# Loading a second stage's first operands under the tail of the first, on one Trainium2 core

## The chip, the cores and the metric

The kernel runs on one core of one Trainium2 chip. The core's engines each run their own stream of instructions and meet through semaphores: TensorE (PE) multiplies matrices, VectorE (DVE) and ScalarE (ACT) work element by element and read TensorE's results, GpSimd (POOL) works element by element on tiles of the on-chip memory, and SyncE (SP) in this kernel only issues transfers and raises semaphores. The metric is the time of one execution on the device in microseconds (us).

## The reference

The input x is 2 x 1024 tokens of 128 features. The output is x plus two branches, both computed from it.

```python
x = L0_attn_x
xn = _layernorm(x, axis=-1)
x = x + _L0_attn_ref(xn, ...) + _L0_ffn_ref(xn, ...)
```

The first branch is an attention with 16 heads of 8 features, in which each row of scores keeps only its largest 716 of 1024 entries (the others are set to -10000 ahead of the softmax).

```python
scores = jnp.einsum('bhqd,bhkd->bhqk', q, k) * D ** (-0.5)
topk_vals, topk_idx = jax.lax.top_k(scores, k_top)
sparse = jnp.full_like(scores, NEG_FILL)
sparse = sparse.at[bi, hi, ti, topk_idx].set(topk_vals)
attn = jax.nn.softmax(sparse, axis=-1)
```

The second branch is a transformer of 6 layers. Each has an attention with 16 heads of 64 features, in which a window of 32 tokens sees itself and the window before, and a gated MLP; both read a stream in which half of the features are shifted by one token. q and k are scaled to length one, multiplied by learnt scales and rotated by tables that depend on the position.

```python
for i in range(DEPTH):
    x = attn_layer(shift_tokens(x), Wqkv[i], q_scale[i], k_scale[i], Wo[i]) + x
    x = ffn_layer(shift_tokens(x), ln_g[i], ln_b[i], W1[i], b1[i], W2[i], b2[i]) + x
```

## The kernel before

The program is five parts, one behind the other: `front` (layer norm, the projections of the first branch), `topk_attention`, `repair` (redoes marked rows; none is marked here), `local_transformer` and `join` (output projection, the sum, the stores). Each is a block of its own, in which every engine has one list of instructions, written out in the code in the order in which that engine runs it; a block ends when all engines have come to its end. Nothing but semaphores orders the engines inside a block.

`topk_attention` needs q and k in three bfloat16 parts each (`q_parts`, `k_parts`, 12 KB per partition each). For each of 32 groups (2 batches x 16 heads) SyncE copies slices of these parts into one of four slots of `q_stack` and `k_stack`, 18 transfers a group (L675, L676), each of which raises the slot's semaphore `s_qk` by 16. SyncE runs up to four groups ahead of the arithmetic. The parts are not read once the last group's stacks are made.

`local_transformer` works on tiles of 128 tokens, 16 tiles a layer, 96 in all, in a software pipeline over pairs of tiles. A prologue fills the pipeline, then pairs follow in a loop. What matters here is the prologue:

- SyncE issues the rotary tables and the masks (L1077, L1078, semaphore `s_fix`), raises twelve semaphores that serve as credits, then issues the three thirds of layer 0's `w_qkv`, the scales, `w_o` and the MLP's weights (`prologue`), and then waits for the memsets before it copies windows of v.
- GpSimd clears `k_tt`, `v_tok` and `stream_b` (L1171 to L1173, semaphore `s_const`), waits for the tables and scales and forms `rotary_scaled`, the rotary tables times the layer's scales, in four products (L1218, `s_rot`).
- VectorE turns the masks into `masks_added`, copies the identity to bfloat16, fills a small vector, then waits for `s_const` and `s_rot`; then follows tile 0's chain: q rotated (`q_cos`, `q_sin`, `q_rotated`: L1590, L1594, L1604), sums of squares, reciprocal norms in small Newton steps, k normed (L1653), then tile 1.
- ScalarE waits for the memsets and VectorE's constants, writes the empty window ahead of tile 0's k (`halo`, L1471), copies two shifted tiles of the stream into `x_tile` (`stage`, L1462), and squares q and k out of TensorE's results (`squares`, L1483).
- TensorE waits for `w_o`, then projects q, k and v of tile 0 and 1 (L1248, L1259).

Of the kernel before, what the change touches and what calls it, by code (L numbers as in the profile page):

```python
# [11 lines left out]
BF16 = mybir.dt.bfloat16  # L12
# [4 lines left out]
ds = bass.ds  # L17
# [263 lines left out]
def topk_attention(nc, ctx, M):  # L281
# [26 lines left out]
    with ExitStack() as own:  # L308
# [340 lines left out]
        with nc.Block() as block:  # L649
# [13 lines left out]
            @block.sync  # L663
            def _(sp):
                def stacks(n):
                    b, h = n // HEADS, n % HEADS
                    if n % HEADS == 0:
                        sp.wait_ge(M["parts"], 4 * (b + 1))
                    if n >= SLOTS:
                        sp.wait_ge(s_st, 2 * QT * (n - SLOTS + 1))  # L670
                    head, tokens, ready = slice(HD * h, HD * (h + 1)), slice(T * b, T * (b + 1)), s_qk[n % SLOTS]
                    for i in range(SPLIT):
                        for k in range(SPLIT):
                            row = HD * (SPLIT * i + k)
                            sp.dma_start(qs[row:row + HD, n % SLOTS, :], M["q_parts"][head, i, tokens]).then_inc(ready, 16)  # L675
                            sp.dma_start(ks[row:row + HD, n % SLOTS, :], M["k_parts"][head, k, tokens]).then_inc(ready, 16)  # L676

                for n in range(GROUPS):
                    stacks(n)

# [205 lines left out]
def local_transformer(nc, ctx, A, M):  # L886
# [8 lines left out]
    with ExitStack() as own:  # L895
# [5 lines left out]
        w_qkv = sb("w_qkv", [P, 3 * INNER])  # L901
# [5 lines left out]
        scales = sb("qk_scales", [P, 4, BD])  # L907
        V_SLOTS = 4
        rot = sb("rotary", [P, 4, QT, BD])
        rot_l = sb("rotary_scaled", [P, 4, QT, BD])  # L910
        mask = sb("masks", [P, QT, 2 * WIN])
# [32 lines left out]
        s_fix = sem("b_constants")  # L944
        s_const = sem("b_memsets")
        s_wq = (sem("b_w_q"), sem("b_w_k"))
        s_wv = sem("b_w_v")
        s_wo = sem("b_w_o")
        s_wf = sem("b_w_mlp")
        s_sc = sem("b_scales")  # L950
# [122 lines left out]
        with nc.Block() as block:  # L1073

            @block.sync
            def _(sp):
                sp.dma_start(rot[:], A["b_rot"]).then_inc(s_fix, 16)  # L1077
                sp.dma_start(mask[:], A["b_mask"]).then_inc(s_fix, 16)  # L1078

# [43 lines left out]
                def prologue():  # L1123
                    for i in range(2):
                        weights_qk(0, i)
                    weights_v(0)
                    weights_scales(0)
                    weights_out(0)
                    weights_mlp(0)
                    sp.wait_ge(s_const, 3)  # L1130
                    v_windows(0, 0)
                    v_windows(0, 1)
# [37 lines left out]
            def _(pool):  # L1170
                nc.gpsimd.memset(k_t[:], 0.0).then_inc(s_const, 1)  # L1171
                nc.gpsimd.memset(vt[:], 0.0).then_inc(s_const, 1)
                nc.gpsimd.memset(xb[:], 0.0).then_inc(s_const, 1)  # L1173
                pool.wait_ge(s_fix, 32)
                pool.wait_ge(s_const, 3)
# [39 lines left out]
                def prologue():  # L1215
                    pool.wait_ge(s_sc, 16)
                    for i in range(4):
                        nc.gpsimd.tensor_tensor(rot_l[:, i], rot[:, i], scales[:, i:i + 1, :].to_broadcast([P, QT, BD]),  # L1218
                                                ALU.mult).then_inc(s_rot, 1)
                    pool.wait_ge(s_rot, 4)  # L1220
# [13 lines left out]
            def _(pe):  # L1234
# [144 lines left out]
                def prologue():  # L1379
                    pe.wait_ge(s_wo, 16)  # L1380
# [71 lines left out]
            def _(act):  # L1452
# [81 lines left out]
                def prologue():  # L1534
                    act.wait_ge(s_const, 3)
                    act.wait_ge(s_un, 4)
                    halo(0, 0)
                    stage(0, 0)
                    stage(0, 1)
                    for t in range(2):  # L1540
                        squares(0, t, 0)
                        squares(0, t, 1)
                        v_out(0, t)
                    stage(0, 2)
# [35 lines left out]
            def _(dve):  # L1580
# [148 lines left out]
                def prologue():  # L1729
# [4 lines left out]
                    V.memset(inside[:, 1:QT], 1.0).then_inc(s_un, 1)  # L1734
                    dve.wait_ge(s_const, 3)
# [116 lines left out]
def build(nc, A, out):  # L1852
    with ExitStack() as ctx:
# [8 lines left out]
        M["passed"] = ctx.enter_context(nc.semaphore("waits_passed"))  # L1862
        with ExitStack() as own:
# [5 lines left out]
            with ExitStack() as early:  # L1869
# [4 lines left out]
                    "q_parts": se("q_parts", [P, 3, TOK], BF16), "k_parts": se("k_parts", [P, 3, TOK], BF16),  # L1874
# [4 lines left out]
                topk_attention(nc, early, M)  # L1879
# [78 lines left out]
```

## Time and profile before

| | us |
|---|---|
| median of 3 runs (lowest to highest) | 3607.56 (3605.79 to 3607.59) |
| the profiled execution | 3609.04 |
| its span | 3607.2 |
| busy in the span: PE, DVE, ACT, POOL | 2799.8, 2911.4, 2974.2, 808.5 |

The page of the profile gives each engine's busy time, then the span in 40 slices of 90 us in which each digit is the busy share in tenths. The slices up to the sixteenth are `front` and `topk_attention`, the seventeenth holds the end of the attention and `repair`, the eighteenth the prologue of `local_transformer`, and from there on its tiles run to the end. The granted clock of TensorE is given as a share of full speed: 0.5 is 1.2 GHz, 1.0 is 2.4 GHz. "x4" behind a row means that four like instructions are put together; their time is from the first's start to the last's end. What stands in brackets at a row's end is how long the engine was idle before it and what ended that.

### The profile page before, as it was taken

The page shows a single profiled execution, that of the slowest core. Times are in us where ns is not written, and L with a number is a line of the kernel's source. Part 1 is how long each engine was busy: PE and PEld are TensorE (multiplying, and loading weights), DVE is VectorE, ACT ScalarE, POOL GpSimd, SP SyncE. Part 2 cuts the span into 40 slices and gives each one's busy share as a digit, 9 for nine tenths or more (in the row PEclk, how much of TensorE's full clock was granted, in tenths as well). Part 3 has the DMA queues.
Part 4 walks back from the last instruction along what each step waited for, and adds up shares of the span by engine and source line. Part 5 has one row for each costly group of instructions (what it writes and reads, how often), then busy time and mean ns, then how long its engine had stood idle before and what let it go on. Part 6 is the DMA issues. An engine that isn't in the chain of part 4 may idle for free. (4 is left out here: it accounts for less than half of the span.)

```text
span 3607.2 us, 109689 instructions
## 1 busy us (share of the span) xinstructions
PE 2799.8 (78%) x41202; PEld 1922.3 (53%) x41203; DVE 2911.4 (81%) x5796; ACT 2974.2 (82%) x5825; POOL 808.5 (22%) x576
## 2 busy tenths in 40 slices
PE   5266666666666666667899999999999999999986
PEld 3044444444444444444566666666666666666664
DVE  5799999999999999967777777777777777777773
ACT  3899999999999999945777778787877778787774
POOL 0000000000000000014443443434343434434340
PEclk7555555555555555568999999999999999999998
DMA  0000000000000000012222222222222222222221
GB/s 22 7 8 8 8 7 8 7 7 7 7 8 8 8 8 8 4 47 54 57 58 70 58 58 72 56 63 54 74 53 59 69 59 64 50 74 54 64 50 35
DMA packets 93508, 134.37 MB, mean 37 GB/s; under 512 B 32512, under 2 KB 34688, under 8 KB 92928
## 3 DMA queue, kind: packets, MB, share of 16 engines
q1 hardware_dynamic: 93312, 131.89, 14.9%
q8 instruction: 107, 1.75, 0.2%
q14 instruction: 89, 0.73, 0.1%
HBM read 20.62 MB, written 1.05 MB: 6 GB/s over the span
## 5 line engine op out<-in xcount | busy, mean ns | idle before, releaser
L371 PE MATMUL ps<-q_stack,k_stack 72*128 72x128 bf16 x2048 | 415.4, 290 | 294.1 <-ACT exps_t_a L438 290.4
L423 ACT ACTIVATE junk_act<-scores,points 128x1024 bf16<-128x1024 f32 x512 | 582.2, 1147 | 34.5 <-DVE points L500 34.4
L371 PEld LDWEIGHTS ps<-q_stack,k_stack 72*128 72x128 bf16 x2048 | 276.2, 136 | 382.4 <-issue 367.0
L1506 ACT ACTIVATE exps_b<-ps,less_max,rnorm_q_scaled 128x64 f32<-128x64 f32 x1536 | 464.1, 440 | 18.8 <-DVE less_max L1666 17.3
L1185 POOL TENSOR_TENSOR k_cos<-k_normed,rotary_scaled 128x1024 f32<-128x1024 f32 x96 | 226.3, 2358 | 897.9 <-PE ps L1267 650.6
L373 PE MATMUL ps<-minus_ident,drops 128*128 128x128 bf16 x2048 | 421.5, 293 | 0.0
L358 PE MATMUL ps<-k_stack,q_stack 72*128 72x512 bf16 x512 | 230.0, 568 | 225.6 <-DVE scores L470 206.1
L1248 PE MATMUL ps<-w_qkv,x_tile 128*128 128x512 f32 x768 | 385.4, 605 | 23.7 <-DMA w_o<-b_wo 17.0
L657 POOL COPY v_head<-v_a 128x64 f32<-128x64 f32 x32 | 7.5, 236 | 1508.4 <-PE ps L386 1478.3
L470 DVE TENSOR_SCALAR_CACHE_REDUCE scores<-ps 128x1024 f32<-128x1024 f32 x256 | 309.8, 1219 | 35.6 <-PE ps L358 34.7
L438 ACT ACTIVATE exps_t_a<-ps 128x512 f32<-128x512 f32 x512 | 279.5, 593 | 38.8 <-PE ps L373 38.8
L423 ACT ACTIVATE junk_act<-scores,first_points 128x1024 bf16<-128x1024 f32 x256 | 290.9, 1148 | 17.1 <-DVE scores L470 16.8
L535 DVE MAX8 top<-near 128x8 f32<-128x1024 f32 x256 | 300.3, 1215 | 0.0
L512 DVE TENSOR_SCALAR_CACHE_REDUCE near<-scores 128x1024 bf16<-128x1024 f32 x256 | 294.0, 1214 | 0.0
L373 PEld LDWEIGHTS ps<-minus_ident,drops 128*128 128x128 bf16 x2048 | 278.1, 136 | 19.3 <-issue 17.9
L430 ACT ACTIVATE scores<-scores,points 128x1024 f32<-128x1024 f32 x256 | 275.5, 1143 | 4.4 <-DVE points L500 4.4
L386 PE MATMUL ps<-exps_t_a,v_head 128*32 128x128 f32 x4096 | 251.3, 388 | 32.9 <-ACT exps_t_a L438 32.9
L1662 DVE TENSOR_REDUCE max_b<-ps 128x16 f32<-128x1024 f32 x96 | 117.6, 1225 | 175.9 <-PE ps L1301 161.7
L1188 POOL TENSOR_TENSOR k_sin<-k_normed,rotary_scaled 128x512 f32<-128x512 f32 x192 | 240.7, 1276 | 0.0
L1719 DVE SCALAR_TENSOR_TENSOR hidden<-ps,b,gelu 128x256 f32<-128x256 f32 x144 | 69.1, 480 | 199.9 <-ACT gelu L1531 199.9
L1483 ACT ACTIVATE squares<-ps 128x1024 f32<-128x1024 f32 x192 | 196.2, 1022 | 38.9 <-PE ps L1248 36.7
L1193 POOL TENSOR_TENSOR k_sin<-k_sin,k_cos 128x1024 f32<-128x1024 f32 x96 | 226.2, 2356 | 7.5
(208 smaller groups left out, 6498.5 us busy)
## 6 DMA issues: line engine op xcount, KB each, us to landing
v_windows<-v_tok SPq DMA_DIRECT2D x1536, 64.0 KB, 2.0
w_qkv<-b_wqkv SPq DMA_DIRECT2D x18, 512.0 KB, 3.6
q_stack<-q_parts SPq DMA_DIRECT2D x288, 16.0 KB
k_stack<-k_parts SPq DMA_DIRECT2D x288, 16.0 KB
w_o<-b_wo SPq DMA_DIRECT2D x6, 512.0 KB, 3.6
w<-b_w SPq DMA_DIRECT2D x6, 341.0 KB, 3.1
w<-b_w SPq DMA_DIRECT2D x6, 192.0 KB, 2.9
x<-x_t SPq DMA_DIRECT2D x1, 1024.0 KB, 4.9
```

Of the source, the lines that this page charges most:

```text
L371: nc.tensor.matmul(out, ks[:, n % SLOTS, P * c:P * (c + 1)], qs[:, n % SLOTS, P * j:P * (j + 1)], start=True, stop=False)
L373: mm = nc.tensor.matmul(out, drop[:, j, P * c:P * (c + 1)], M["minus_i"][:], start=False, stop=True)
L386: mm = nc.tensor.matmul(ps[lane:lane + LANE, o:o + P], M["vh"][:, n % 2, c, :], ET[:, j % 2, c, :], start=(c < 4), stop=(c >= 4))
L423: nc.scalar.activation(junk_a[:, j % 2, :], S[:, g, j, :], ACT.Sign, bias=at, accum_out=cnt[:, g, k, j:j + 1]).then_inc(s_ct, 1)
L430: nc.scalar.activation(S[:, g, j, :], S[:, g, j, :], ACT.Identity, bias=pt[:, g, 3, j:j + 1]).then_inc(s_d, 1)
L438: nc.scalar.activation(ET[:, j % 2, 4 * h:4 * h + 4, :], ps[:, BANK * (4 + h):BANK * (5 + h)], ACT.Exp, scale=EXP_SCALE).then_inc(s_ex, 1)
L470: V.tensor_scalar(S[:, n % 2, j, :], ps[:, 2 * BANK * (j % 2):2 * BANK * (j % 2 + 1)], 1.0, None, ALU.mult, ALU.max, accum_out=mx[:, n, j: ...
L512: V.tensor_scalar(junk_d[:, j % 4, :], S[:, g, j, :], 0.0, None, ALU.is_ge, ALU.add, accum_out=num[:, g, j:j + 1]).then_inc(s_num, 1)
L535: V.max(top8[:, n, j, :], Y[:, j % 2, :].bitcast(F32)).then_inc(s_t8, 1)
L1188: nc.gpsimd.tensor_tensor(rs[:, :, H2 * a:H2 * (a + 1)], kn[:, :, H2 * (1 - a):H2 * (2 - a)], rot_l[:, 3, ds(tile(u, d) % QT, 1), H2 * a:H ...
L1248: mm = nc.tensor.matmul(ps[:, BANK * i:BANK * (i + 1)], xst[:, p, :], w_qkv[:, BANK * i:BANK * (i + 1)], start=True, stop=True)
L1506: ins = nc.scalar.activation(pe_[:, h, :], ps[:, at:at + 2 * WIN], ACT.Exp, bias=less[:, h:h + 1], scale=rq[:, d % 2, h:h + 1])
```

## The change

The tiles for the first weights, and one tile that holds the rotary tables, the masks and the scales side by side, are now allocated for the whole program. Until the last stacks are made they serve, read as bfloat16, as `q_parts` and `k_parts`, which no longer have space of their own. Behind its last stack SyncE waits until all stacks have landed and issues the six loads there, in the block of the top-k attention. In the prologue of `local_transformer` these loads are gone, TensorE's wait for `w_o` is gone, two memsets go from GpSimd to VectorE, the third goes behind GpSimd's four products, and ScalarE's waits and its copy into `k_tt` go behind the first v tile. The later layers' loads are unchanged.

```diff
-def topk_attention(nc, ctx, M):
+def topk_attention(nc, ctx, A, M):
...
+                def for_local_transformer():
+                    for slot in range(SLOTS):
+                        sp.wait_ge(s_qk[slot], 32 * SPLIT * SPLIT * (GROUPS // SLOTS))
+                    w = A["b_wqkv"][ds(0, 1)].rearrange("l p n -> (l p) n")
+                    for third, name in enumerate(("b_w_q", "b_w_k", "b_w_v")):
+                        at = slice(INNER * third, INNER * (third + 1))
+                        sp.dma_start(M["w_qkv"][:, at], w[:, at]).then_inc(M[name], 16)
+                    sp.dma_start(M["rotary"], A["b_rot"]).then_inc(M["b_constants"], 16)
+                    sp.dma_start(M["masks"], A["b_mask"]).then_inc(M["b_constants"], 16)
+                    sp.dma_start(M["scales"], A["b_scales"][ds(0, 1)].rearrange("l p a d -> (l p) a d")).then_inc(M["b_scales"], 16)
+
                 for n in range(GROUPS):
                     stacks(n)
+                for_local_transformer()
...
-                sp.dma_start(rot[:], A["b_rot"]).then_inc(s_fix, 16)
-                sp.dma_start(mask[:], A["b_mask"]).then_inc(s_fix, 16)
...
                 def prologue():
-                    for i in range(2):
-                        weights_qk(0, i)
-                    weights_v(0)
-                    weights_scales(0)
                     weights_out(0)
...
-                nc.gpsimd.memset(k_t[:], 0.0).then_inc(s_const, 1)
-                nc.gpsimd.memset(vt[:], 0.0).then_inc(s_const, 1)
-                nc.gpsimd.memset(xb[:], 0.0).then_inc(s_const, 1)
                 pool.wait_ge(s_fix, 32)
-                pool.wait_ge(s_const, 3)
...
+                    nc.gpsimd.memset(k_t[:], 0.0).then_inc(s_const, 1)
                     pool.wait_ge(s_rot, 4)
...
                 def prologue():
-                    pe.wait_ge(s_wo, 16)
                     for d in range(2):
...
                 def prologue():
-                    act.wait_ge(s_const, 3)
-                    act.wait_ge(s_un, 4)
-                    halo(0, 0)
                     stage(0, 0)
...
                         squares(0, t, 1)
+                        if t == 0:
+                            act.wait_ge(s_const, 3)
+                            act.wait_ge(s_un, 4)
                         v_out(0, t)
+                        if t == 0:
+                            halo(0, 0)
...
                     V.memset(inside[:, 1:QT], 1.0).then_inc(s_un, 1)
+                    V.memset(vt[:], 0.0).then_inc(s_const, 1)
+                    V.memset(xb[:], 0.0).then_inc(s_const, 1)
                     dve.wait_ge(s_const, 3)
                     dve.wait_ge(s_rot, 4)
...
+        M["w_qkv"], M["b_tables"] = sb("w_qkv", [P, 3 * INNER]), sb("b_tables", [P, 3 * INNER])
...
-                    "q_parts": se("q_parts", [P, 3, TOK], BF16), "k_parts": se("k_parts", [P, 3, TOK], BF16),
+                    "q_parts": M["w_qkv"][:].bitcast(BF16).rearrange("p (i t) -> p i t", i=3),
+                    "k_parts": M["b_tables"][:].bitcast(BF16).rearrange("p (i t) -> p i t", i=3),
```

GpSimd at the start of `local_transformer`, first before, then now (`rotary_scaled` is the product of the tables and the scales; `b_tables` holds both):

```order
41 L1171 MEMSET k_tt 128x2560
42 L1172 MEMSET v_tok 128x4096
43 L1173 MEMSET stream_b 128x2050
44 L1218 ISA
45 L1218 TENSOR_TENSOR rotary_scaled<-rotary,qk_scales 128x512 [waits b_scales,b_memsets,b_constants]
46 L1218 TENSOR_TENSOR rotary_scaled<-rotary,qk_scales 128x512 x3
47 L1185 TENSOR_TENSOR k_cos<-k_normed,rotary_scaled 128x1024 [waits b_qk_read,b_rotary_ready]
```

```order
41 L1217 ISA
42 L1217 TENSOR_TENSOR rotary_scaled<-b_tables 128x512 [waits b_scales,b_constants]
43 L1217 TENSOR_TENSOR rotary_scaled<-b_tables 128x512 x3
44 L1219 MEMSET k_tt 128x2560
45 L1184 TENSOR_TENSOR k_cos<-k_normed,rotary_scaled 128x1024 [waits b_qk_read,b_rotary_ready]
```

The products now stand ahead of the one memset that GpSimd keeps, and no longer wait for the memsets.

VectorE at the same place, before and now:

```order
1967 L1731 TENSOR_SCALAR masks_added<-masks 128x512 [waits b_constants]
1968 L1732 CAST ident_bf<-ident 128x128
1969 L1733 MEMSET has_window_before 128x1
1970 L1734 MEMSET has_window_before 128x7
1971 L1590 TENSOR_TENSOR q_cos<-ps,rotary_scaled 128x1024 [waits b_squared,b_rotary_ready,b_memsets]
```

```order
1967 L1732 TENSOR_SCALAR masks_added<-b_tables 128x512 [waits b_constants]
1968 L1733 CAST ident_bf<-ident 128x128
1969 L1734 MEMSET has_window_before 128x1
1970 L1735 MEMSET has_window_before 128x7
1971 L1736 MEMSET v_tok 128x4096
1972 L1737 MEMSET stream_b 128x2050
1973 L1591 TENSOR_TENSOR q_cos<-ps,rotary_scaled 128x1024 [waits b_squared,b_rotary_ready,b_memsets]
```

Two memsets of 4096 and 2050 elements per partition now stand ahead of `q_cos`, which waits for the same three semaphores as before.

## Rows read from the trace of the kernel before

**Rows 1.** Busy time by stretch, from the attention's last products to tile 0
```profile
core 0: us, PE busy (x) PEld busy (x) DVE busy (x) ACT busy (x) POOL busy (x), PEclk, DMA share, GB/s
...
1606.10:1619.00 12.90, 0.00 (x0) 0.00 (x0) 0.75 (x4) 1.58 (x5) 8.75 (x5) 0.50 0.87 318
1619.00:1626.00 7.00, 6.88 (x10) 3.01 (x11) 1.93 (x3) 1.36 (x2) 3.61 (x3) 0.58 0.01 2
```

**Rows 2.** Waits from 1600 to 1660 us: total, times, longest
```profile
PE ps L1248 <- DMA w_o<-b_wo: 17.0, 1, 17.0
...
DVE q_cos L1590 <- ACT squares L1483: 10.0, 1, 10.0
DVE masks_added L1731 <- DMA masks<-b_mask: 9.1, 1, 9.1
...
POOL rotary_scaled L1218 <- DMA qk_scales<-b_scales: 4.1, 1, 4.1
```

**Rows 3.** Timeline of all engines from 1606 to 1625 us: start, duration
```profile
1606.16 0.34 SPq L1077 DMA_DIRECT2D rotary<-b_rot  x1
1606.18 2.23 POOL L1171 MEMSET k_tt<- 128x2560 f32 x1 [4.10 <-POOLq L749]
1606.56 1.32 SPq L1078 DMA_DIRECT2D masks<-b_mask  x1
1608.35 3.51 POOL L1172 MEMSET v_tok<- 128x4096 f32 x1
1608.65 1.28 SPq L1086 DMA_DIRECT2D w_qkv<-b_wqkv  x3
...
1613.29 0.60 DVE L1731 TENSOR_SCALAR masks_added<-masks 128x512 bf16<-128x512 f32 x1 [9.14 <-DMA masks<-b_mask]
...
1613.98 0.06 DVE L1734 MEMSET has_window_before<- 128x7 f32 x1
...
1614.60 1.24 ACT L1462 COPY x_tile<-stream_a 64x128 f32<-64x128 f32 x4
1617.68 4.92 POOL L1218 TENSOR_TENSOR rotary_scaled<-rotary,qk_scales 128x512 f32<-128x512 f32 x4 [4.07 <-DMA qk_scales<-b_scales]
1619.12 6.51 PE L1248 MATMUL ps<-w_qkv,x_tile 128*128 128x512 f32 x8 [17.03 <-DMA w_o<-b_wo]
1622.91 1.02 ACT L1483 ACTIVATE squares<-ps 128x1024 f32<-128x1024 f32 x1 [7.07 <-PE ps L1248]
1624.07 1.23 DVE L1590 TENSOR_TENSOR q_cos<-ps,rotary_scaled 128x1024 f32<-128x1024 f32 x1 [10.03 <-ACT squares L1483]
```

**Rows 4.** Timeline of the same engines from 1630 to 1640 us
```profile
1630.17 1.02 ACT L1483 ACTIVATE squares<-ps 128x1024 f32<-128x1024 f32 x1 [2.19 <-DVE sum_sq L1614]
...
1634.17 3.75 PE L1248 MATMUL ps<-w_qkv,x_tile 128*128 128x512 f32 x4 [5.11 <-DVE k_normed L1653]
...
1639.01 2.29 DVE L1614 TENSOR_REDUCE sum_sq<-squares 128x32 f32<-128x2048 f32 x1 [0.19 <-ACT squares L1483]
```

**Rows 5.** The last stack's last transfer, in SyncE's queue
```profile
1467.49 0.64 SPq L676 DMA_DIRECT2D k_stack<-k_parts  x1
```

**Rows 6.** GpSimd's groups by line: count, busy us, mean ns
```profile
L1200 POOL TENSOR_TENSOR rotary_scaled<-rotary,qk_scales 128x256 f32 (+1 forms) x94 | 72.8, 775 | 0.0
...
L1172 POOL MEMSET v_tok<- 128x4096 f32 x1 | 3.5, 3511 | 0.0
...
L1171 POOL MEMSET k_tt<- 128x2560 f32 x1 | 2.2, 2231 | 4.1 <-POOLq L749 4.1
...
L754 POOL MEMSET r_ones<- 128x1024 f32 x1 | 1.0, 951 | 0.0
```

**Rows 7.** VectorE's memsets in the front, by line
```profile
L134 DVE MEMSET stream_a<- 128x2050 f32 x1 | 1.8, 1767 | 0.4 <-issue 0.4
L136 DVE MEMSET v_head<- 128x368 f32 x1 | 0.4, 365 | 0.0
```

**Rows 8.** Timeline: VectorE's sum_sq alone, and beside GpSimd's k_sin
```profile
1630.09 0.18 DVE L1618 TENSOR_SCALAR sum_sq<-sum_sq 128x32 f32<-128x32 f32 x1
...
1640.03 2.36 POOL L1193 TENSOR_TENSOR k_sin<-k_sin,k_cos 128x1024 f32<-128x1024 f32 x1
...
1641.33 1.09 DVE L1618 TENSOR_SCALAR sum_sq<-sum_sq 128x32 f32<-128x32 f32 x1
```

**Rows 9.** VectorE's last instruction of `repair`, from the timeline
```profile
1603.89 0.27 DVE L813 TENSOR_SCALAR marks_before<-marks_before_f 1x256 int32<-1x256 f32 x1
```

More of the change, by code:

```diff
@@ L900, in local_transformer @@
         GROUPS_B = GROUPS_L * DEPTH
-        w_qkv = sb("w_qkv", [P, 3 * INNER])
+        w_qkv = M["w_qkv"]
         w_o = sb("w_o", [P, PAIRS, P])
@@ L906, in local_transformer @@
         vecs = sb("ln_g_ln_b_b2", [P, 3])
-        scales = sb("qk_scales", [P, 4, BD])
         V_SLOTS = 4
-        rot = sb("rotary", [P, 4, QT, BD])
+        rot, mask, scales = M["rotary"], M["masks"], M["scales"]
         rot_l = sb("rotary_scaled", [P, 4, QT, BD])
-        mask = sb("masks", [P, QT, 2 * WIN])
         unseen = sb("masks_added", [P, QT, 2 * WIN], BF16)
@@ L942, in local_transformer @@
         hid = sb("hidden", [P, 3, GROUP])
-        s_fix = sem("b_constants")
+        s_fix = M["b_constants"]
         s_const = sem("b_memsets")
-        s_wq = (sem("b_w_q"), sem("b_w_k"))
-        s_wv = sem("b_w_v")
+        s_wq = M["b_w_q"], M["b_w_k"]
+        s_wv = M["b_w_v"]
         s_wo = sem("b_w_o")
         s_wf = sem("b_w_mlp")
-        s_sc = sem("b_scales")
+        s_sc = M["b_scales"]
         s_rot = sem("b_rotary_ready")
@@ L1862, in build @@
         M["passed"] = ctx.enter_context(nc.semaphore("waits_passed"))
+        M["w_qkv"], M["b_tables"] = sb("w_qkv", [P, 3 * INNER]), sb("b_tables", [P, 3 * INNER])
+        ROT, SEEN, SCALES = 4 * QT * BD, QT * 2 * WIN, 4 * BD
+        M["rotary"] = M["b_tables"][:, 0:ROT].rearrange("p (a q e) -> p a q e", a=4, e=BD)
+        M["masks"] = M["b_tables"][:, ROT:ROT + SEEN].rearrange("p (q k) -> p q k", q=QT)
+        M["scales"] = M["b_tables"][:, ROT + SEEN:ROT + SEEN + SCALES].rearrange("p (a e) -> p a e", a=4)
+        for name in ("b_constants", "b_w_q", "b_w_k", "b_w_v", "b_scales"):
+            M[name] = ctx.enter_context(nc.semaphore(name))
         with ExitStack() as own:
@@ L1878, in build @@
                 front(nc, early, A, M)
-                topk_attention(nc, early, M)
+                topk_attention(nc, early, A, M)
             repair(nc, M)
```

## The prediction, made before the change was timed

> **What bounds the kernel now.** I began with the page's busy slices, in which the passage from the top-k attention to the local transformer shows as a dip in the seventeenth and eighteenth of the 40 slices, and cut that passage with the view of busy time by stretch [rows 1]. The reader is to see there that from 1606.1 to 1619.0 us TensorE does nothing, VectorE works 0.75 us and ScalarE 1.58 us, while the DMA share is 0.87: twelve microseconds of a kernel that otherwise computes without pause are spent on loading. The view of waits [rows 2] says who stands for what: TensorE 17.0 us until w_o lands, VectorE 9.1 us until the masks land, GpSimd 4.1 us until the scales land, and then VectorE another 10.0 us for the first Square. The timeline [rows 3] gives the order. The synchronisation queue opens the block at 1606.16 with the rotary tables and the masks, then three thirds of w_qkv, the scales and w_o as the eighth transfer; GpSimd spends 7.6 us on three memsets; TensorE starts at 1619.12, the Square runs at 1622.91, and VectorE's first rotation q_cos starts at 1624.07.
>
> From there VectorE is the bound for a while. In [rows 4] it goes from 1624.07 to 1639.01 with one pause of 0.19 us, and TensorE's next k projection (1634.17) waits for VectorE's k_normed. So all that follows hangs on the start of q_cos: if that comes x us earlier, the 96 tiles behind it, with the same waits among themselves, should too. The question is when q_cos can start.
>
> **The change part by part.** The time is counted against the profiled execution: 3609.04 us with a span of 3607.2; the median of the runs shown is 3607.56, 1.5 us lower, and I subtract the saving from the median.
>
> *Loads moved.* Six transfers go from 1606 to the place behind the last stack, whose last issue ends at 1468.13 [rows 5]. They are 3 x 512 + 1024 + 256 + 128 KB = 2944 KB; at the 318 GB/s of the stretch in which they ran before [rows 1] that is 9.5 us, so they have landed near 1480, 126 us before anybody asks. Nothing is queued behind them on that queue but the block's end. The loads cost nothing as long as the attention does not slow under them; GpSimd's memset of 4096 in the middle of the old load took 3511 ns, 0.83 ns for each element that it has more than the one of 1024 (951 ns), which ran with idle queues [rows 3, 6]; the one of 2560 (2231 ns) lies on the same line, so I take no slowing.
>
> *TensorE's start.* w_o is no longer waited for ahead of the first projection; it is now first in its queue and first needed by project_out, which ran near 1673. What is late next: the credits of the synchronisation queue and ScalarE's two copies. The twelve credits took the time from 1607.88 to 1608.65 [rows 3], 0.064 us each; the one for the stream is the sixth, 0.39 us. ScalarE's order now begins with the copies, 1.24 / 4 = 0.31 us each [rows 3]. So TensorE starts at about 1606.16 + 0.39 + 0.62 + 0.1 = 1607.3, 11.8 us earlier, with the clock at 0.50 as before [rows 1]. From its start to VectorE's q_cos it took 1624.07 - 1619.12 = 4.95 us, so the Square would allow q_cos at 1612.25.
>
> *GpSimd.* The order is turned round: the four table products (4.92 us), then the memset of k_tt (2.23 us) [rows 3]: 1606.18 + 7.15 = 1613.33. q_cos waits for both.
>
> *VectorE.* masks_added to the last small memset took 1613.29 to 1614.04, 0.75 us [rows 3]. Two large memsets come behind. From the memsets of VectorE in [rows 7], (1767 - 365) / (2050 - 368) = 0.834 ns per element with 59 ns fixed: v_tok (4096) 3.47 us, stream_b (2050) 1.77 us. Undisturbed: 1606.18 + 0.75 + 5.24 = 1612.17.
>
> But here VectorE works beside GpSimd, which it did not before. [Rows 8] show what that does: a TENSOR_SCALAR on sum_sq takes 0.18 us alone and 1.09 us when it starts inside GpSimd's k_sin, and it ends 0.03 us after k_sin does. masks_added is the same kind of operation and ident_bf a like copy; each may wait for one table product of 1.23 us. With none waiting q_cos is ready at GpSimd's 1613.33; with both waiting the memsets end at 1612.17 + 2.46 = 1614.63, and GpSimd, which lets both pass (about 0.5 us), at 1613.8. I take 1614.4, near the upper end, because the row that is nearest shows a full wait. Saved: 1624.07 - 1614.4 = **9.7 us**.
>
> The page VectorE: DVE Perf Modes of the Trainium skill (section Zero memsets can be issued as uint32) says that a memset takes one cycle per element; at the 0.96 GHz that Trainium Kernel Development and Optimization gives for VectorE, I estimate 6146 x 1.04 ns = 6.4 us for the two. By that the saving would be 8.5 us and the time 3599.1; the rows here say 0.834 ns, and the sum goes by them.
>
> *ScalarE.* The copy of k_tt's first window (0.51 us) moves behind v_out of tile 0. There ScalarE sat idle 2.19 us before its next Square [rows 4], which covers it; without that cover it would cost 0.5 us. v_out's new wait for the memsets ends at 1614.4, and ahead of it stands only the Square of k, which ends about 1615: no cost. Behind it queue the Squares of tile 1, needed by VectorE some 15 us after q_cos.
>
> *What the trace does not show* is whether TensorE, ScalarE and VectorE can go at once when the block opens; before, each had 7 us of waiting there. From below 0; from above the whole passage of the last boundary, 1604.16 (VectorE's last of repair) to 1606.18, which is 2.0 us [rows 3, 9]. I take 0, since two engines start at once in that row, and keep 2.0 for the range.
>
> **Rivals.**
> 1. *VectorE's memsets also exclude GpSimd.* For it: GpSimd and VectorE do block one another in [rows 8]. Against: a memset reads nothing, and no row shows one beside GpSimd. Price: masks_added and ident_bf pass between products until 1609.15, the third product ends 1610.4, v_tok's memset 1613.9, the fourth product 1615.1, stream_b's memset 1616.9, k_tt's memset 1619.1. Saved 1624.07 - 1619.1 = 5.0 us: 3602.6, within 0.2%.
>    The page SBUF — State Buffer of the Trainium skill (section Who interferes with whom) has it that a VectorE instruction with at most one SBUF input outside the two-port modes does not contend with GpSimd; by that this rival falls. No row here shows it for a memset.
> 2. *Slower: the tiles of the local transformer get longer.* Tables and scales become one buffer and, with w_qkv, stand elsewhere; GpSimd's refresh of the scaled tables reads them 94 times and VectorE and TensorE read beside it. If that stretched each of the 96 tile periods by 0.2 us it would cost 19.2 us: 3607.56 - 9.7 + 19.2 = 3617.1. It breaks even at 0.10 us per tile. Against it: shapes and reads stay the same, and that refresh is 775 ns in the mean [rows 6] on an engine that is busy 22% of the span.
> 3. *The change doesn't do what it says*: the loads get under way only when the attention ends, because a stack counter fills late, or TensorE finds another late transfer. Then w_o still comes first, but the thirds take their time: 1.5 MB and tables at 318 GB/s are again 9.5 us, and perhaps 2 us remain: 3605.6. Against it: the attention itself needs these stacks landed, and it runs on through 1600.
>
> **How the numbers follow.** The forecast, 3607.56 - 9.7 = **3597.9 us**, gets 0.81; its own range goes from 3595.6 (q_cos as soon as the Square allows, 11.8 us saved) to 3599.9 (2.0 us of late starting). Rival 1 gets 0.11, rival 2 0.04, rival 3 0.04. What a measurement of this kernel can tell from no change is about 0.2%, 7.2 us, so the forecast counts as faster and rivals 1 and 3 as the same: 0.81, 0.15, 0.04. The range is the forecast's own, carried 0.6 us down, a third of the 1.8 us between the runs before (3605.79 to 3607.59), and 1.6 us up towards rival 1: 3595.0 to 3601.5; rivals 1 to 3, 0.19, lie outside.
>
> **What would show each step.** The six transfers stand near 1470 in the list of issues and none but w_o and the MLP's at 1606; TensorE's first x_tile product starts near 1607.3 with an idle time that ends on ScalarE; q_cos is released by the memsets, near 1614.4, and not by the Square. Waits of masks_added show as 1 to 1.5 us in place of 0.60. If stream_b's memset ends before 1613 the port term was nothing; if k_tt's memset starts behind it, rival 1 holds. The distance from q_cos to the end of the span should be as before, 3607.2 - 1624.07 = 1983.1 us; if it is longer by more than 2 us the head start is given back in the tiles, and the forecast is wrong there.

## The result, and the profile after

| | before | after |
|---|---|---|
| median of 7 runs each, us | 3607.59 | 3597.72 |
| lowest to highest, us | 3603.33 to 3613.61 | 3590.01 to 3604.38 |
| profiled execution, us (span) | 3609.04 (3607.2) | 3597.72 (3596.0) |
| VectorE / ScalarE / GpSimd busy, us | 2911.4 / 2974.2 / 808.5 | 2917.4 / 2977.3 / 805.5 |

The ratio is 0.9968, 95% interval 0.9955 to 0.9981: faster by 9.9 us in the medians. The forecast was 3597.9, with 3595.0 to 3601.5 as its range. That total came out nearly exact because two of its terms were wrong by about the same amount in opposite directions, and because this pair of medians happened to lie as far apart as it does: in the two later comparisons of the same two kernels the medians differ by 7.80 and 11.55 us. Both are shown below.

The timeline of after, all engines, from the last instruction of `repair` to the second tile (start, duration, in square brackets the idle time before it and what ended that). It answers to [rows 3] and [rows 9].

```profile
1602.34 0.27 DVE L825 TENSOR_SCALAR marks_before<-marks_before_f 1x256 int32<-1x256 f32 x1
1604.68 0.43 DVE L1732 TENSOR_SCALAR masks_added<-b_tables 128x512 bf16<-128x512 f32 x1 [2.08 <-PEq L761]
1604.78 5.13 POOL L1217 TENSOR_TENSOR rotary_scaled<-b_tables 128x512 f32<-128x512 f32 x4 [4.26 <-POOLq L761]
1605.03 1.29 DVE L1733 CAST ident_bf<-ident 128x128 bf16<-128x128 f32 x1
1605.05 1.26 ACT L1461 COPY x_tile<-stream_a 64x128 f32<-64x128 f32 x4 [11.85 <-SPq L1089]
1605.35 0.33 SPq L1107 DMA_DIRECT2D w_o<-b_wo  x1
1605.72 6.05 PE L1248 MATMUL ps<-w_qkv,x_tile 128*128 128x512 f32 x8 [5.19 <-ACT x_tile L1461]
...
1606.28 0.06 DVE L1735 MEMSET has_window_before<- 128x7 f32 x1
...
1607.14 3.47 DVE L1736 MEMSET v_tok<- 128x4096 f32 x1 [0.80 <-issue]
...
1609.54 1.02 ACT L1482 ACTIVATE squares<-ps 128x1024 f32<-128x1024 f32 x1 [3.23 <-PE ps L1248]
1609.85 2.23 POOL L1219 MEMSET k_tt<- 128x2560 f32 x1
...
1610.99 1.77 DVE L1737 MEMSET stream_b<- 128x2050 f32 x1 [0.38 <-ACT squares L1482]
...
1612.79 1.22 DVE L1591 TENSOR_TENSOR q_cos<-ps,rotary_scaled 128x1024 f32<-128x1024 f32 x1
...
1622.66 1.22 DVE L1591 TENSOR_TENSOR q_cos<-ps,rotary_scaled 128x1024 f32<-128x1024 f32 x1
```

Absolute times in two executions don't compare, so I measure from R, the end of the last `marks_before`: 1603.89 + 0.27 = 1604.16 before [rows 9], 1602.34 + 0.27 = 1602.61 after. The block opens about 2 us later in both. Before, q_cos started 19.91 us behind R [rows 3]; after, 10.18 us. The three waits for loads of [rows 2] are gone: TensorE starts at 1605.72 on ScalarE's copy, masks_added and GpSimd's products go as soon as the block opens. In their place q_cos now stands right behind VectorE's own memsets (no bracket: it waited for nothing but the instruction before it), while the Square would have let it go at 1609.54 + 1.02 + 0.14 = 1610.70.

The loads themselves, first in SyncE's queue of after, then the busy time from 1467 to 1477 us, in before and then in after (busy us of TensorE, its weight loads, VectorE, ScalarE and GpSimd, then the granted clock, the DMA share, GB/s):

```profile
1465.94 0.64 SPq L676 DMA_DIRECT2D k_stack<-b_tables  x1
1468.03 1.30 SPq L684 DMA_DIRECT2D w_qkv<-b_wqkv  x3
...
1470.53 0.45 SPq L687 DMA_DIRECT2D b_tables<-b_scales  x1
```

```profile
1467.00:1477.00 10.00, 7.57 (x68) 4.87 (x68) 9.09 (x20) 10.00 (x20) 0.00 (x0) 0.50 0.03 6
```

```profile
1467.00:1477.00 10.00, 6.59 (x61) 4.07 (x61) 9.86 (x19) 10.00 (x19) 0.00 (x0) 0.50 0.81 301
```

301 GB/s now move where 6 moved, and ScalarE is busy all the time in both. From the end of the last stack's issue to R it took 1604.16 - 1468.13 = 136.03 us before [rows 5, 9] and 1602.61 - (1465.94 + 0.64) = 136.03 us after. The loads cost nothing that can be seen. In the other traces of the experiments below this stretch takes 135.72 to 138.56 us with the loads in it (most of them 136.0) and 135.83 and 136.70 without, so single executions differ by more than the loads could be told from.

So the 11.2 us between the two spans divide into 1.55 us that after was already ahead at the last stack (1468.13 - 1466.58, before any of the moved loads was issued; the kernel before, traced again, ends its last stack at 1465.51, so this is no more than executions differ), 9.73 us at the transition (19.91 - 10.18), and -0.08 us behind it: q_cos to the end of the span took 1983.13 us before and 1983.21 after.

### The profile page after: what moved, and what is told of

It is laid out like the page before. It is cut to its first block and busy times, and to the rows that moved or that the text cites. A ratio compares the mean times of both kernels' runs of the same rounds, so it can differ in the third digit from the quotient of the medians.

```text
span 3596.0 us, 109691 instructions
## 1 busy us (share of the span) xinstructions
PE 2803.5 (78%) x41202; PEld 1925.8 (54%) x41203; DVE 2917.4 (81%) x5798; ACT 2977.3 (83%) x5825; POOL 805.5 (22%) x574
## 3 DMA queue, kind: packets, MB, share of 16 engines
HBM read 20.62 MB, written 1.05 MB: 6 GB/s over the span
```

## The experiments

My theory: q_cos waits for VectorE's memsets, the loads were the greater part of what was removed, and the new order is worth something only once the loads are gone. Rivals: the gain is the wait for w_o, or the order, or a chance difference between two executions; GpSimd's memset of k_tt or its products, not VectorE's memsets, hold q_cos. Each run is read by the distance from R to q_cos, which in three executions of the changed kernel was 10.18 us each time; total times come beside it where they were taken often enough.

**The two halves of the change, each alone, and the changed kernel again.** The kernel before was timed 29 times beside these, median 3605.82 us.

> The changed kernel once more, as the measure for the three that run beside it. Call t0 the first instruction of the local transformer's block. Theory A (the whole gain is the earlier start of VectorE's first q_cos, all later distances stay): q_cos starts 8.1 us behind t0 as in the first trace (17.9 in the kernel before), q_cos to the end of the span is 1983 us, the time is 9.8 us below the kernel before. Rival B (part of the 11.2 us between the two spans is drift inside the attention, which was already 1.55 us early at its last stack): the same 8.1, but the attention's stretch from last stack to the end of repair is 135.8 us in every trace and the place of the last stack wanders by 1 to 2 us from trace to trace.

3598.02 us (12 runs), ratio 0.998 [0.9971, 0.999]; R to q_cos 10.18. The result stands, with 7.80 us between the medians. The distance from q_cos to the end was expected at 1983 us and is 1986.56: what lies behind the transition differs by 3.4 us between two executions of the changed kernel. The stretch from the last stack to R is 136.03 us again.

> Only the loads are moved; the three memsets stand first in GpSimd's list, ScalarE waits for them and writes k_tt's window before it copies x_tile, TensorE waits for w_o, all as in the kernel before. Theory A: GpSimd clears until t0 + 7.5 us, ScalarE's copies end at t0 + 9.0, the Square allows q_cos at 9.1 + 4.95 = t0 + 14.0, and the products (7.5 + 4.9 = t0 + 12.4) are done before that. So 17.9 - 14.0 = 3.9 us of the gain are the loads' own, and the time is 3.9 us below before. Rival C (the loads are all there is to it, the other edits are hidden): about the whole 9.8 us.

The edit puts the three memsets, ScalarE's early waits and the wait for w_o back:

```diff
+                nc.gpsimd.memset(k_t[:], 0.0).then_inc(s_const, 1)
+                nc.gpsimd.memset(vt[:], 0.0).then_inc(s_const, 1)
+                nc.gpsimd.memset(xb[:], 0.0).then_inc(s_const, 1)
                 pool.wait_ge(s_fix, 32)
+                pool.wait_ge(s_const, 3)
...
+                    pe.wait_ge(s_wo, 16)
...
-                    V.memset(vt[:], 0.0).then_inc(s_const, 1)
-                    V.memset(xb[:], 0.0).then_inc(s_const, 1)
```

R to q_cos 15.99 us, 3.92 less than before, where 3.9 was expected. 3603.18 us (11 runs), ratio 0.999 [0.9982, 0.9999], 2.6 us below before in the medians. Its timeline holds something I had not asked for:

```profile
1604.35 2.23 POOL L1174 MEMSET k_tt<- 128x2560 f32 x1 [4.10 <-POOLq L761]
1604.41 2.45 DVE L1734 TENSOR_SCALAR masks_added<-b_tables 128x512 bf16<-128x512 f32 x1 [2.08 <-PEq L761]
...
1606.52 3.79 POOL L1175 MEMSET v_tok<- 128x4096 f32 x1
1606.78 3.61 DVE L1735 CAST ident_bf<-ident 128x128 bf16<-128x128 f32 x1
...
1613.35 5.52 PE L1251 MATMUL ps<-w_qkv,x_tile 128*128 128x512 f32 x8 [13.09 <-ACT x_tile L1465]
...
1618.32 1.22 DVE L1593 TENSOR_TENSOR q_cos<-ps,rotary_scaled 128x1024 f32<-128x1024 f32 x1 [7.94 <-ACT squares L1486]
```

masks_added, 0.43 us in after, takes 2.45 and ends 0.28 us behind k_tt's memset; ident_bf, 0.22 us where nothing is beside it (order_only, products_after_copies), takes 3.61 and ends 0.08 us behind v_tok's. A GpSimd instruction that only writes holds up these two VectorE operations for as long as it runs. The bound in this kernel is GpSimd's 7.9 us of memsets, for which ScalarE waits ahead of its copies; TensorE waits for the copies.

> Only the order is changed (memsets, ScalarE's list, no wait for w_o ahead of the projections); the loads are issued at the start of the local transformer in the old order. Theory A: TensorE can start when the first third of w_qkv lands, near t0 + 8, but the scales land at t0 + 11.5 as before, GpSimd's products end at 16.4 and its memset of k_tt, which now stands behind them, at t0 + 18.7; q_cos waits for it and comes 0.8 us later than before: time 0.8 us above before, the same within what can be told. Rival D (the wait for w_o was the cost, and taking it out of TensorE's list is what helps): q_cos near t0 + 13, time 5 us below before.

```diff
-                for_local_transformer()
...
+                sp.dma_start(rot[:], A["b_rot"]).then_inc(s_fix, 16)
+                sp.dma_start(mask[:], A["b_mask"]).then_inc(s_fix, 16)
...
+                    for i in range(2):
+                        weights_qk(0, i)
+                    weights_v(0)
+                    weights_scales(0)
```

R to q_cos 19.42 us, where 0.8 us more than before (19.91) was expected: the scales landed sooner than taken, and GpSimd's products started 10.28 us behind the opening in place of 11.5. 3608.08 us (12 runs), ratio 1.0006 [0.9997, 1.0015]: no gain. TensorE starts earlier, but on a third of w_qkv, and q_cos then waits for what the order put last:

```profile
1611.61 6.16 PE L1243 MATMUL ps<-w_qkv,x_tile 128*128 128x512 f32 x8 [11.54 <-DMA w_qkv<-b_wqkv]
...
1614.42 4.94 POOL L1212 TENSOR_TENSOR rotary_scaled<-b_tables 128x512 f32<-128x512 f32 x4 [14.36 <-DMA b_tables<-b_scales]
...
1619.31 2.22 POOL L1214 MEMSET k_tt<- 128x2560 f32 x1
1621.56 1.23 DVE L1586 TENSOR_TENSOR q_cos<-ps,rotary_scaled 128x1024 f32<-128x1024 f32 x1 [4.74 <-POOL k_tt L1214]
```

With the loads late, the memset of k_tt behind the products costs what the earlier TensorE gains. Taking out the wait for w_o was therefore not the gain by itself. 3.9 us from the loads, 0.5 or less from the order (the two traces of before have 19.91 and, below, 19.07), 9.7 from both: each removes the bound that the other leaves standing.

> The changed kernel, but all three large memsets on GpSimd behind its four products, in the order v_tok, k_tt, stream_b; VectorE's q_cos no longer waits for memsets (that wait stands ahead of tile 1's norms), ScalarE waits for v_tok's before v_out and for k_tt's before the window. Theory A: in the changed kernel's trace the Square would have allowed q_cos at 1610.70, which is t0 + 6.0; VectorE's memsets held it until 8.1. So q_cos at t0 + 6.0, distance to the end 1983 us, time 2.1 us below the changed kernel (less than the timing can tell, so the trace decides). Rival E (given back behind it: v_out comes 0.5 us later, GpSimd's k_cos stands behind 7.6 us of memsets): q_cos at t0 + 6.0 and a distance to the end that is 1 to 2 us longer.

All three memsets on GpSimd, but behind its products, and each consumer waits only for the one it needs:

```diff
+                    nc.gpsimd.memset(vt[:], 0.0).then_inc(s_const, 1)
                     nc.gpsimd.memset(k_t[:], 0.0).then_inc(s_const, 1)
+                    nc.gpsimd.memset(xb[:], 0.0).then_inc(s_const, 1)
...
-                    V.memset(vt[:], 0.0).then_inc(s_const, 1)
-                    V.memset(xb[:], 0.0).then_inc(s_const, 1)
-                    dve.wait_ge(s_const, 3)
...
+                        if t == 1:
+                            dve.wait_ge(s_const, 3)
```

R to q_cos 8.07 us, 2.11 less than in after (6.0 us behind the opening was expected, 5.99 measured), and q_cos waits for the Square:

```profile
1611.10 1.23 DVE L1594 TENSOR_TENSOR q_cos<-ps,rotary_scaled 128x1024 f32<-128x1024 f32 x1 [4.34 <-ACT squares L1484]
...
1615.89 1.80 POOL L1221 MEMSET stream_b<- 128x2050 f32 x1
...
1617.12 0.61 DVE L1622 TENSOR_SCALAR sum_sq<-sum_sq 128x32 f32<-128x32 f32 x1
```

VectorE's memsets did hold q_cos. But 0.42 us comes back within one tile: sum_sq takes 0.61 us in place of 0.18 and ends 0.04 us behind GpSimd's memset of stream_b, and the second tile's q_cos starts 10.29 us behind the first, 9.87 in after (1622.66 - 1612.79). From q_cos to the end it is 1986.0 us in place of the expected 1983, of which 0.42 stands in the first tile; the rest can't be told from the 3.4 us by which two executions of the changed kernel differ there. 3593.34 us (5 runs), ratio 0.9965 [0.9952, 0.9978]; timed beside it the changed kernel has 0.998 [0.9971, 0.999], and the intervals overlap.

**One step at a time.** These four ran once each, on another chip; only their traces are used.

> The kernel before once more, for a second trace. Theory A: q_cos starts 17.9 us behind t0 (the block's first instruction), q_cos to the end of the span is 1983.1 us, last stack to the end of repair 135.8 us. Rival B (drift between executions is as large as the steps argued about): these three distances differ from the first trace's by 1 us or more.

The kernel before, unchanged: R to q_cos 19.07, 0.84 less than in the first trace, as TensorE waits 16.18 us for w_o and not 17.03; q_cos to the end 1979.42 us in place of 1983.13; last stack to R 136.70 in place of 136.03. So the transition saves 9.73 us against one trace of before and 8.89 against the other. The same kernel differs from itself by 3.7 us in a part that the change doesn't touch, so a single total proves nothing here.

masks_added takes 2.14 us in this trace: it starts beside GpSimd's memset of stream_b and ends 0.28 us behind it, as in loads_only behind k_tt's. In the first trace its 0.60 us [rows 3] end 0.28 us behind the same memset.

> The changed kernel with VectorE's memset of v_tok cut into four of 1024 elements, and the one of stream_b done twice, one behind the other. In the changed kernel's trace an idle time of 0.80 us stands ahead of the 4096 and one of 0.38 us ahead of the 2050, put down to nothing. Theory F (the idle time is part of the memset, which takes 1.04 ns per element and of which the row shows the last 0.834): each piece of 1024 is shown as 0.9 us, the four follow one another at about 1.07 us, each 2050 stands 2.1 us behind the last, and q_cos comes 2.1 to 2.2 us later than in the changed kernel, t0 + 10.3. Rival G (the idle time is a wait for GpSimd's products or for the start of a first memset): 0.8 us ahead of the first piece alone, the others at 0.9 us spacing, q_cos 1.8 us later at most. Rival H (GpSimd's k_tt and not VectorE's memsets holds q_cos): no shift beyond 1.4 us.

v_tok's memset in four pieces, and stream_b cleared twice:

```diff
-                    V.memset(vt[:], 0.0).then_inc(s_const, 1)
+                    for i in range(V_SLOTS):
+                        at = V.memset(vt[:, i], 0.0)
+                    at.then_inc(s_const, 1)
+                    V.memset(xb[:], 0.0).then_inc(s_twice, 1)
+                    dve.wait_ge(s_twice, 1)
```

```profile
1605.14 0.91 DVE L1738 MEMSET v_tok<- 128x1024 f32 x1 [0.16 <-issue]
1606.21 0.91 DVE L1738 MEMSET v_tok<- 128x1024 f32 x1 [0.16 <-issue]
1607.29 0.91 DVE L1738 MEMSET v_tok<- 128x1024 f32 x1 [0.16 <-issue]
1608.36 0.91 DVE L1738 MEMSET v_tok<- 128x1024 f32 x1 [0.16 <-issue]
...
1609.65 1.77 DVE L1740 MEMSET stream_b<- 128x2050 f32 x1 [0.38 <-issue]
1611.91 1.77 DVE L1742 MEMSET stream_b<- 128x2050 f32 x1 [0.49 <-ACT squares L1483]
1613.71 1.23 DVE L1592 TENSOR_TENSOR q_cos<-ps,rotary_scaled 128x1024 f32<-128x1024 f32 x1
```

R to q_cos 12.46, 2.28 more than after (2.1 to 2.2 expected). The pieces of 1024 stand 1.07 us apart, 1.05 ns per element, though each row shows 0.91; and one more stream_b costs 2.26 us from start to start (1611.91 - 1609.65), not the row's 1.77, with 0.11 us more idle time (0.49 for 0.38) at the wait that the edit puts between the two. The idle time ahead of a memset is part of it: it grows with the memset's size (0.16, 0.38, 0.80 us at 1024, 2050, 4096), and one start-up cost per instruction would not. Nor is it a wait for GpSimd: in order_only the same 0.80 stands ahead of v_tok's memset at 1611.21, and GpSimd's first product starts only at 1614.42.

> The changed kernel, but GpSimd's first product waits until VectorE has made masks_added and ident_bf. In the changed kernel's trace ident_bf took 1.29 us beside the products, against 0.21 in the kernel before. Theory I (it waited for a running product to end): ident_bf takes 0.21 us, VectorE's memsets end 1.0 us earlier (t0 + 7.1), the products start 0.6 us later and are shown with 4.9 instead of 5.13 us, k_tt's memset ends near t0 + 7.9 and q_cos starts then, 0.2 us earlier than before. Rival J (ident_bf is slow for another reason, as its place behind the block's start): still 1.3 us, q_cos at t0 + 8.1 or later.

GpSimd's products wait until VectorE has made masks_added and ident_bf (`pool.wait_ge(s_un, 2)` ahead of them):

```profile
1602.96 0.43 DVE L1733 TENSOR_SCALAR masks_added<-b_tables 128x512 bf16<-128x512 f32 x1 [2.08 <-PEq L761]
1603.30 0.22 DVE L1734 CAST ident_bf<-ident 128x128 bf16<-128x128 f32 x1
...
1603.67 4.95 POOL L1218 TENSOR_TENSOR rotary_scaled<-b_tables 128x512 f32<-128x512 f32 x4 [4.86 <-DVE has_window_before L1736]
...
1608.54 2.25 POOL L1220 MEMSET k_tt<- 128x2560 f32 x1
1610.82 1.22 DVE L1592 TENSOR_TENSOR q_cos<-ps,rotary_scaled 128x1024 f32<-128x1024 f32 x1 [0.86 <-POOL k_tt L1220]
```

ident_bf takes 0.22 us in place of 1.29, and v_tok's memset starts 1.39 us behind masks_added in place of 2.46, but R to q_cos is 9.94, only 0.24 less: k_tt's memset, 0.86 us behind, takes over as the bound, as expected. The wait of ident_bf for one product is real, and worth little by itself.

> The changed kernel with TensorE's wait for w_o put back ahead of the first projection. w_o is now the first transfer of its block. Theory A: it is issued at t0 + 0.7 and lands 3.6 us later, the median of the later layers, so TensorE starts at t0 + 4.3 instead of 1.0, the Square allows q_cos at t0 + 9.3, and q_cos comes 1.2 us later than in the changed kernel. Rival K (with the loads moved that wait is hidden by VectorE's memsets): q_cos at t0 + 8.1.

Only `pe.wait_ge(s_wo, 16)` is put back ahead of the first projection:

```profile
1608.07 5.93 PE L1248 MATMUL ps<-w_qkv,x_tile 128*128 128x512 f32 x8 [8.83 <-DMA w_o<-b_wo]
...
1613.02 1.23 DVE L1592 TENSOR_TENSOR q_cos<-ps,rotary_scaled 128x1024 f32<-128x1024 f32 x1 [1.57 <-ACT squares L1483]
```

R to q_cos 11.71, 1.53 more than after (1.2 expected). Though w_o is now first in its queue, waiting for it costs TensorE 3.65 us (6.76 us from R to the first matmul, 3.11 in after) and q_cos 1.53, since the memsets cover the rest.

**A version that clears only what is read before it is written.**

> The changed kernel, but only what is read before it is written is cleared: 1024 elements of v_tok on 32 partitions, one column of stream_b, 256 elements of k_tt, all on VectorE; GpSimd clears nothing. The credit that ScalarE's first copy waits for is raised second instead of sixth. Theory A (q_cos is held by VectorE's memsets, 6.4 of the 8.1 us behind the block's opening): counted from the end of repair, q_cos came at 10.18 us in the changed kernel and at 8.07 with the memsets on GpSimd, where the Square held it; here the Square comes 0.25 us earlier still, so q_cos at 7.8, and tile 0 takes the 9.87 us of the changed kernel to tile 1's q_cos, and not 10.29 as with the memsets on GpSimd, since no memset runs beside VectorE's Newton steps: 2.4 us saved. Rival (the Square does not come earlier, since ScalarE is not ready before): q_cos at 8.07. The time: 2 us below the changed kernel; the spread over the first ten tiles (185 to 195 us in the traces so far, with stretches of lower clock) is larger than that, so the trace decides.

```diff
-                    nc.gpsimd.memset(k_t[:], 0.0).then_inc(s_const, 1)
...
-                    V.memset(vt[:], 0.0).then_inc(s_const, 1)
-                    V.memset(xb[:], 0.0).then_inc(s_const, 1)
+                    V.memset(vt[3 * WIN:, V_SLOTS - 1, :, :], 0.0).then_inc(s_const, 1)
+                    V.memset(xb[:, :, 0:1], 0.0).then_inc(s_const, 1)
+                    V.memset(k_t[:, 1, :, P:P + WIN], 0.0).then_inc(s_const, 1)
```

Besides, SyncE gives the stream's credit second, not sixth. The trace:

```profile
1603.32 0.91 DVE L1735 MEMSET v_tok<- 32x1024 f32 x1 [0.30 <-issue]
1604.30 0.06 DVE L1736 MEMSET stream_b<- 128x2 f32 x1
1604.36 0.27 DVE L1737 MEMSET k_tt<- 128x256 f32 x1
...
1607.15 1.22 DVE L1590 TENSOR_TENSOR q_cos<-ps,rotary_scaled 128x1024 f32<-128x1024 f32 x1 [2.52 <-ACT squares L1481]
```

R to q_cos 7.86 (7.8 expected): q_cos waits for the Square again, VectorE is ready 2.52 us ahead of it, and the second tile follows at the usual 9.87 us (1617.02), with nothing given back. (Ahead of v_tok's 32x1024 stands 0.30 us, not the 0.16 of a 128x1024 piece: the size alone does not give that idle time, and what else does is not shown.)

> The changed kernel on the same chip as the run beside it. Counted from the end of repair, q_cos at 10.18 us and tile 1's q_cos 9.87 us behind it, as in both traces so far. If the time's drift comes from stretches of lower granted clock in the first ten tiles (theory L), the time from the first k_cos to the eleventh lies between 185 and 195 us and is the longer the more of such stretches the clock by slices shows, at 10 us for each 20 us at the lower level; if it comes from somewhere else (rival M), it is the same 188 to 190 us as in the two traces of this kernel whatever the clock shows.

Three kernels were timed beside one another here: the kernel before 3608.46 us (12 runs); the small memsets 3596.21 us (6 runs), ratio 0.9965 [0.9953, 0.9977]; the changed kernel 3596.91 us (6 runs), 0.9966 [0.9955, 0.9978], 11.55 us below before, again with 10.18 and 9.87 us in its trace. The version beats the kernel before. That it also beats the changed kernel is shown at the transition (2.3 us) and not in the time: 2 us were expected, the medians differ by 0.7 us, and the runs spread over 5 to 10 us.

**Where the drift sits.** Behind q_cos the executions of one kernel differ by several us. The view of GpSimd's k_cos shows it in the first tiles: first to eleventh k_cos, of before, of before again, and of the split memsets (count, shortest/median/longest ns, first and last start):

```profile
L1185 POOL TENSOR_TENSOR k_cos<-k_normed,rotary_scaled x11: 2348/2354/2367, 1634.2 to 1822.3; 128x1024 f32<-128x1024 f32 x11
```

```profile
L1185 POOL TENSOR_TENSOR k_cos<-k_normed,rotary_scaled x11: 2347/2356/2370, 1631.4 to 1816.2; 128x1024 f32<-128x1024 f32 x11
```

```profile
L1185 POOL TENSOR_TENSOR k_cos<-k_normed,rotary_scaled x11: 2347/2355/2373, 1623.8 to 1819.3; 128x1024 f32<-128x1024 f32 x11
```

The same stretches by busy time, in that order:

```profile
1634.20:1822.30 188.10, 160.12 (x2921) 105.94 (x2922) 141.37 (x271) 133.79 (x306) 84.88 (x53) 0.96 0.23 56
```

```profile
1631.40:1816.20 184.80, 158.84 (x2921) 105.04 (x2921) 140.05 (x270) 133.84 (x306) 87.06 (x52) 0.97 0.24 57
```

```profile
1623.80:1819.20 195.40, 167.89 (x2921) 111.97 (x2921) 140.78 (x270) 134.49 (x306) 85.96 (x52) 0.92 0.22 52
```

The same 2921 matmuls take 188.1, 184.8 and 195.4 us at a mean granted clock of 0.96, 0.97 and 0.92; length times clock is 180.6, 179.3 and 179.8 us. VectorE's and ScalarE's busy times hardly move.

So the longer times go with a lower clock: from 1720 to 1740 us it is 0.83 in the mean in memset_split_twice and 1.00 in before, so for part of such a stretch it stands at the lower level (1.2 GHz). In all twelve traces the first ten tiles take 184.8 to 195.4 us, in the changed kernel's three 189.6, 188.2 and 190.8 at a clock of 0.94, 0.95 and 0.93, as after_third's first expectation had it; from the sixteenth to the seventy-sixth k_cos it is 1191.4 to 1191.7 us in all of them. The other part of the drift is at the end: behind the last k_cos 92.1 to 99.1 us pass, at 0.89 in small_memsets (92.1) and 0.82 in w_o_wait_kept (99.1).

That the transition's edits bring or spare such dips is not shown: before and its repeat differ by 3.3 us in the first ten tiles without any edit, while q_cos to the end takes longest in memset_split_twice and w_o_wait_kept (1991.3 and 1991.5 us, one execution each; 1979.4 to 1986.6 in five of before and of the changed kernel). Why the dips come when they do stays open.

## Why the prediction was right, and where it was not

The opening is the first instruction of the local transformer's block, at 1606.16 in before and at 1604.68 in after. (The dip that the prediction starts from stands, counted from one, in the eighteenth and nineteenth slices of the page; the eighteenth, from 1533 to 1623 us, holds the attention's end, `repair` and the prologue. The stretch of [rows 1], on which the rest goes, is read rightly.)

- **The loads cost nothing: held.** 136.03 us from the last stack to R with and without them; they were issued from 1468.03 to 1470.98, over 131 us ahead of R.
- **TensorE's start at the opening + 1.14 us: held.** It came at +1.04 (1605.72 - 1604.68), released by ScalarE's copy as said. The Square would have allowed q_cos at +6.02, forecast +6.09.
- **GpSimd done at the opening + 7.6 with both waits: held nearly.** k_tt's memset ends at +7.40 (1609.85 + 2.23 - 1604.68).
- **"0.834 ns per element with 59 ns fixed": this step failed.** 5.24 us for the two memsets became 0.80 + 3.47 + 0.38 + 1.77 = 6.42 us from the end of the last small memset to the end of the second large one, 1.18 us more. The slope was read from the rows of [rows 7] alone; the row of stream_a there has "0.4 <-issue" beside its 1767 ns, and I took that for idle time. With it (0.38 in after), 2050 elements take 2.15 us, which is 1.05 ns each and what memset_split_twice shows as the spacing. The page VectorE: DVE Perf Modes of the Trainium skill (section Zero memsets can be issued as uint32), one cycle per element, gave 6.4 us in the prediction; the trace agrees with it (6.42), and it should have been weighed against that 0.4 us rather than against the slope.
- **Both small operations wait for a product, 2.46 us: this term was mis-sized too.** masks_added started 0.10 us ahead of GpSimd and ran 0.43 us; only ident_bf waited, 1.29 us. From the opening to the first large memset's own start (1607.14 - 0.80 = 1606.34) it took 1.66 us in place of the undisturbed 0.75: 0.91 us, where the value taken was 2.23 (1614.4 - 1612.17). products_after_copies takes the wait away and moves the memsets forward by 1.07. The small operations there take 0.58 us from masks_added's start (1602.96 to 1603.54): the 0.75 read from [rows 3] was not undisturbed, since masks_added stood beside GpSimd's memset of stream_b. So the wait cost 1.08 us (1.66 - 0.58), not 2.23, and the base was 0.17 too large.
- **The sum.** q_cos came at +8.11 us, forecast 1614.4 - 1606.16 = +8.24: 1.18 too little in one term, 1.3 too much in the other. With the waiting term alone read right, VectorE would have been ready by the forecast's own terms at 1613.1 and GpSimd's memset, at 1613.3 to 1613.8, would have been the bound: 3596.8 to 3597.3. With the memsets alone read right, 3599.1. Both lie in the range, so the sign was safe and the exactness was luck. The trace that the sum was made on belongs to the luck: on before_again's, with w_o landing sooner, the transition saves 8.89 us and not 9.73.
- **Start of the block, ScalarE's moved copy, v_out's wait: held.** The block opens 2.07 us behind R, 2.00 before, and v_out starts 0.07 us behind the Square of k ahead of it (1612.90, 1612.83); the second tile follows at 9.87 us in after and with the smallest memsets alike.
- **The range.** Its lower end, 11.8 us saved, is 3607.56 - 11.8 = 3595.8 and not 3595.6, and GpSimd's own 1613.33 would not have allowed it (3596.8); the result does not hang on either.
- **Rivals.** The first falls: GpSimd's four products take 5.13 us beside masks_added, ident_bf and VectorE's memset of v_tok, 4.92 before [rows 3], and 4.95 in products_after_copies where of VectorE only the memset runs beside them; and k_tt's memset starts at 1609.85, ahead of stream_b's. The page SBUF — State Buffer of the Trainium skill (section Who interferes with whom) has it that a VectorE instruction with at most one SBUF input, outside the two-port modes, does not contend with GpSimd, and the trace agrees for the memset, by that 4.95. The second, longer tiles, falls with the sixty tiles from the sixteenth to the seventy-sixth k_cos, 1191.5 us before and 1191.7 after, where 0.2 us per tile would have been 12 us; that the whole way to the end agrees to 0.08 us (1983.13, 1983.21) shows less, as it drifts by several us. The third falls with the loads' place in the queue.

## What to carry to other kernels

Read an instruction's cost from the spacing of several in a row, or from its row together with the idle time "issue" ahead of it; a slope fitted to the rows alone can leave out a part that grows with the size. When several late things meet at one point, moving one of them shows little: here the loads alone gave 3.9 us at the transition, the order 0.5 or less, both 9.7 (against the first trace of before). And where runs drift by several us, measure from an event ahead of the change to the one it should move (10.18 us in three executions), and ask the total only whether the sign agrees.

## What the runs showed of the hardware that was not expected

- A memset in fp32 on VectorE, from 1024 elements per partition up, occupies 1.04 to 1.05 ns per element; its row shows the last 0.834 ns per element and 59 ns, and the rest stands ahead of it as idle time "issue" (0.16, 0.38, 0.80 us at 1024, 2050, 4096 elements on 128 partitions).
- GpSimd's memset, which reads nothing, holds up VectorE's TENSOR_SCALAR and CAST until it ends: 2.45 and 3.61 us in place of 0.43 and 0.22 (loads_only), and 0.61 in place of 0.18 for a TENSOR_SCALAR of 128x32 (memsets_on_gpsimd). The reverse is not so: VectorE's memset did not slow GpSimd's products (4.95 us for four beside it, 4.92 without).
- Where GpSimd has several instructions in a row, a waiting VectorE operation gets in between two of them: ident_bf took 1.29 us beside four products of 1.23 us each, so it went after one and not after all four.
- The first ten tiles of the local transformer took 184.8 to 195.4 us for the same instructions, at a mean granted clock of 0.97 to 0.92, and the stretch behind the last k_cos 92.1 to 99.1 us, at 0.90 to 0.82.
